# Batch norm in halves of the columns with its first tile alone, a reordered head of the edge pass, and fewer identity turns in three gaps, in a four-layer GNN kernel

### What does this kernel compute?

```python
def pre(x): return jnp.maximum(_layernorm(x, axis=-1), 0.0)
def mish(x): return x * jnp.tanh(jax.nn.softplus(x))

# layer 0: edge pass, then node pass; x is 10000 x 512, 5000 edges, edge_attr is 5000 x 64
edge_feat = jnp.concatenate([h[src], h[dst], edge_attr], axis=-1)
m = mish(mish(edge_feat @ W1 + b1) @ W2 + b2)
agg = jax.ops.segment_sum(m, dst, num_segments=n)
u = mish(jnp.concatenate([h, agg], axis=-1) @ W3 + b3)
x = x + layernorm(h + u @ W4 + b4) * gamma + beta

# layer 1, h = pre(x), with loops added to the edges: three times
z = h @ W[l].T
agg = jax.ops.segment_sum(z[src] * norm[:, None], dst, num_segments=N) + b[l]
mean = jnp.mean(agg, axis=0)
var = jnp.mean((agg - mean) ** 2, axis=0)
h = jax.nn.relu(gamma[l] * (agg - mean) * jax.lax.rsqrt(var + BN_EPS) + beta[l])
...
# layer 2: x + three GCN layers of pre(x); layer 3: x + relu([h, mean of neighbours] @ W + b)
```

### What does the change do?

Edge pass: the first load of W1 is cut in three (source rows, then the destination rows after the fourth gather has landed, then attributes), W2 is loaded ahead of the late setup, and the splits, norms and gathers of group 0 are reordered to follow those pieces. For groups 1 and 2 the first two turns and their splits move up into the end of the W1 product of the group before. The one-hot tables are built for 5 tiles in one instruction, eight times. The high part of W3b is split at the end of group 1 and the low part in four pieces in group 2. Batch norm: statistics of four tiles are taken three tiles sooner, those of the last part are ordered so that the last tile comes at the end, and aggregation, power, scale and bias go in two halves of the columns; tile 0 is applied alone and split, and tiles 1 to 3 after it. `keep_warm` goes from 120, 120 and 104 to 80, 80 and 76 turns. Counts of semaphores follow. Blank lines of the diff are dropped, and removed lines that the kernel above shows are cut in two places.

```diff
-        def prepare(dve, k):
...
+        def prepare(dve, b):
+            ks, n = slice(b * n_grp, (b + 1) * n_grp), (n_grp + 2) * b - (b > 0)
+            def spread(col, size):
+                return col[:, ks].rearrange("p (k o) -> p k o", o=1).to_broadcast([P, n_grp, size])
+            def lanes(size):
+                return iota_row[:, 0:size].rearrange("p (o a) -> p o a", o=1).to_broadcast([P, n_grp, size])
+            dve.tensor_tensor(of_tile[:, ks, :], lanes(NTT), spread(tile_f, NTT), ALU.is_equal).then_inc(s_prep, 1)
+            dve.tensor_tensor(of_node[:, ks, :], lanes(P), spread(node_f, P), ALU.is_equal).then_inc(s_prep, 1)
+            n += 2
+            for k in range(b * n_grp, (b + 1) * n_grp):
+                if k > 0:
+                    dve.wait_ge(s_prep, n)
+                    dve.tensor_tensor(earlier[:, k, :], earlier[:, k - 1, :], of_tile[:, k - 1, :],
+                                      ALU.add).then_inc(s_prep, 1)
+                    n += 1
...
             setup_sync(sp)
+            sp.dma_start(w1_raw[:, 0:KC, :], chunks(a[L0 + "W1"][0:D, :])).then_inc(S("W1wide_wl"), 16)
             sp.wait_ge(s_const, 7)
-            sp.dma_start(w1_raw[:, 0:2 * KC, :], chunks(a[L0 + "W1"][0:2 * D, :])).then_inc(S("W1wide_wl"), 16)
-            sp.dma_start(w1_raw[0:DE, 2 * KC, :], a[L0 + "W1"][2 * D:2 * D + DE, :]).then_inc(S("W1wide_wl"), 16)
+            sp.wait_ge(*at_dma("Erows", 3, 16))
+            sp.dma_start(w1_raw[:, KC:2 * KC, :], chunks(a[L0 + "W1"][D:2 * D, :])).then_inc(S("W1_dst"), 16)
+            sp.dma_start(w1_raw[0:DE, 2 * KC, :], a[L0 + "W1"][2 * D:2 * D + DE, :]).then_inc(S("W1_attr"), 16)
             for g in range(2):
                 attr_load(sp, g)
+            sp.dma_start(w_raw[:, :, :], chunks(a[L0 + "W2"])).then_inc(S("W2wl"), 16)
             setup_sync_late(sp)
-            sp.dma_start(w_raw[:, :, :], chunks(a[L0 + "W2"])).then_inc(S("W2wl"), 16)
...
-            edge_gather(pool, 0)
+            edge_gather(pool, 0, 0, 7)
             edge_pow(pool, 0, 0)
+            edge_gather(pool, 0, 7, 8)
+            edge_gather(pool, 1, 0, 3)
             edge_pow(pool, 0, 1)
+            edge_gather(pool, 1, 3, 8)
             setup_pool_late(pool)
-            edge_gather(pool, 1)
...
+                        elif g < 2 and c == 8:
+                            edge_turn(pe, g + 1, 0)
                         edge_w1(pe, g, c)
                         if g == 1 and c >= 5:
                             ranks_tensor(pe, 2 * (c - 5))
                             ranks_tensor(pe, 2 * (c - 5) + 1)
+                if g < 2:
+                    edge_turn(pe, g + 1, 1)
...
-                    if j >= 2 and g + 1 < EG:
+                    if j >= 2 and 2 <= g < EG - 1:
                         edge_turn(pe, g + 1, j - 2)
...
-            act.wait_ge(*at("W1wide_wl", 32))
-            split_hi(act, "W1", wa_hi, w1_raw, 0, WC)
-            for i in range(8):
+            act.wait_ge(*at("W1wide_wl", 16))
+            split_hi(act, "W1", wa_hi, w1_raw, 0, KC)
+            for i in range(4):
                 edge_norm(act, 0, i)
             edge_z_scalar(act, 0, 0)
             edge_z_scalar(act, 0, 1)
...
                     edge_mish(act, 1, 0, 0, 0)
                     edge_mish(act, 1, 0, 0, 1)
                 for c in range(WC):
-                    if c + 2 < WC:
+                    if c + 2 < WC and not (g == 2 and c == 0):
                         edge_z_scalar(act, g, c + 2)
+                    if g == 0 and c == 0:
+                        for i in range(4):
+                            edge_norm(act, 0, 4 + i)
+                    if g == 0 and c == 1:
+                        act.wait_ge(*at("W1_dst", 16))
+                        split_hi(act, "W1", wa_hi, w1_raw, KC, KC)
+                        act.wait_ge(*at("W1_attr", 16))
+                        split_hi(act, "W1", wa_hi, w1_raw, 2 * KC, 1)
                     if g >= 1:
                         if c < 6:
                             edge_mish(act, 1, g - 1, 1 + c // 2, c % 2)
...
                     if g == 0 and c == 3:
                         act.wait_ge(*at("W2wl", 16))
                         split_hi(act, "W2", wc_hi, w_raw, 0, KC)
-                    if g == 0 and c == 8:
+                    if g < 2 and c == 8:
+                        edge_z_scalar(act, g + 1, 0)
+                    if g == 1 and c == 8:
                         act.wait_ge(*at("W3bwl", 16))
                         split_hi(act, "W3b", wd_hi, w_raw, 0, KC)
+                if g < 2:
+                    edge_z_scalar(act, g + 1, 1)
                 for o in range(4):
                     if g >= 1:
                         edge_mish(act, 2, g - 1, o, 0)
                         edge_mish(act, 2, g - 1, o, 1)
                 if g == EG - 1:
                     break
+                if g == 1:
+                    edge_z_scalar(act, 2, 2)
                 for j in range(4):
                     if g >= 2:
                         edge_out(act, g - 2, j)
                     edge_norm(act, g + 1, 4 + j)
                     if g >= 1 and j < 2:
                         edge_mish(act, 1, g, 0, j)
-                    if j >= 2:
+                    if j >= 2 and g >= 2:
                         edge_z_scalar(act, g + 1, j - 2)
...
-            for i in range(8):
+            for i in range(4):
                 edge_stats(dve, 0, i)
-                if i == 4:
-                    edge_shift(dve, 0, 0)
             split_lo(dve, "W1", wa_hi, wa_lo, w1_raw, 0, 2)
+            edge_shift(dve, 0, 0)
+            for i in range(4, 8):
+                edge_stats(dve, 0, i)
+            edge_z_vector(dve, 0, 0)
+            edge_z_vector(dve, 0, 1)
             edge_shift(dve, 0, 1)
             setup_vector_late(dve)
-            edge_z_vector(dve, 0, 0)
-            edge_z_vector(dve, 0, 1)
             ready = 0
             for g in range(EG):
                 for c in range(WC):
...
                         edge_shift(dve, g + 1, 0)
                     if g == 0 and c == 3:
                         split_lo(dve, "W2", wc_hi, wc_lo, w_raw, 0, KC)
-                    if g == 0 and c == 8:
-                        split_lo(dve, "W3b", wd_hi, wd_lo, w_raw, 0, KC)
-                    if g < 2:
-                        for _ in range(3):
-                            if ready < ET and not (g == 1 and c >= 5):
-                                prepare(dve, ready)
-                                ready += 1
+                    if g == 2 and c % 2 == 1:
+                        split_lo(dve, "W3b", wd_hi, wd_lo, w_raw, c // 2, 1)
+                    if g == 0 and 2 <= c < 8 or g == 1 and c < 2:
+                        prepare(dve, ready)
+                        ready += 1
+                    if g < 2 and c == 8:
+                        edge_z_vector(dve, g + 1, 0)
                     if g == 1 and c >= 5:
                         ranks_vector(dve, 2 * (c - 5))
                         ranks_vector(dve, 2 * (c - 5) + 1)
...
                     edge_shift(dve, g + 1, 1)
                 for o in range(4):
                     edge_v(dve, 1, g, o)
+                if g < 2:
+                    edge_z_vector(dve, g + 1, 1)
                 if g >= 1:
                     edge_clip(dve, 1, g, 0)
                     edge_clip(dve, 1, g, 1)
...
                         if o >= 1:
                             edge_u(dve, 2, g - 1, o - 1)
                     edge_u(dve, 2, g - 1, 3)
-                if g + 1 < EG:
+                if 2 <= g < EG - 1:
                     edge_z_vector(dve, g + 1, 0)
                     edge_z_vector(dve, g + 1, 1)
                 if g == 0:
                     edge_clip(dve, 1, 0, 0)
                     edge_clip(dve, 1, 0, 1)
-            assert ready == ET
+            assert ready == ET // n_grp
...
-            pool.wait_ge(*at(p_ + "bn", KC + 1))
-            pool.tensor_tensor(bn_rs[:, :], bn_rs[:, :], minus_half[:, 0:KC], ALU.pow).then_inc(S(p_ + "bnp"), 1)
+            for h, ready in ((0, 3), (1, 6)):
+                hs = slice(2 * h, 2 * h + 2)
+                pool.wait_ge(*at(p_ + "bn", ready))
+                pool.tensor_tensor(bn_rs[:, hs], bn_rs[:, hs], minus_half[:, hs], ALU.pow).then_inc(S(p_ + "bnp"), 1)
...
         def moments(dve, l, q, c):
             p_, cs = f"A{l}", slice(c * P, (c + 1) * P)
-            if q < NQ - 1:
-                dve.wait_ge(*at(p_ + "kev", 4 * q + 4))
-                dve.bn_stats(st_all[:, c, q, :], kept[:, group(q), cs]).then_inc(S(p_ + "kst"), 1)
-            else:
-                dve.wait_ge(*at(p_ + "kev", NT))
-                dve.bn_stats(st_all[:, c, q, :], kept[:, 4 * q:full_nt, cs]).then_inc(S(p_ + "kst"), 1)
+            dve.wait_ge(*at(p_ + "kev", 4 * q + 4))
+            dve.bn_stats(st_all[:, c, q, :], kept[:, group(q), cs]).then_inc(S(p_ + "kst"), 1)
+        def last_moments(dve, l):
+            p_, q = f"A{l}", NQ - 1
```

(94 more changed lines are left out.)

### What does the profiler show before the change?

The page is one execution under the profiler, slowest core; times in us unless marked ns, Lnnn a source line. Parts: engine busy times, 40 slices in busy tenths (PEclk is TensorE's granted clock), DMA queues, the critical chain, the costliest instruction groups (busy, mean ns, idle before and its releaser), DMA issues.

```text
span 3802.4 us, 54292 instructions
## 1 busy us (share of the span) xinstructions
PE 3685.4 (97%) x18013; PEld 2945.2 (77%) x18013; DVE 2874.3 (76%) x5486; ACT 2200.5 (58%) x3594; POOL 1508.4 (40%) x1747
## 2 busy tenths in 40 slices
PE   6899998999999998999999999999999999999999
PEld 5788876777777775688578768888888887887887
DVE  7666656999999986844864497776777997886777
ACT  4676675555555555644754486764444444665444
POOL 3343104565656655300610162222224665664222
PEclk9999999999999999999999999999999999999999
DMA  3243332333333326522422345663334664333333
GB/s 119 61 126 120 104 123 77 94 94 94 94 94 94 94 79 213 164 97 97 145 88 97 112 141 190 220 217 108 109 108 141 181 179 137 109 108 104 110 108 104
DMA packets 270984, 461.58 MB, mean 121 GB/s; under 512 B 65090, under 2 KB 75714, under 8 KB 270706
## 3 DMA queue, kind: packets, MB, share of 16 engines
q1 hardware_dynamic: 212466, 354.90, 27.7%
q0 software_dynamic: 58240, 103.18, 10.1%
HBM read 298.06 MB, written 243.48 MB: 142 GB/s over the span
## 4 chain that ended last, share of the span: by engine, by line
PE 87%; DVE 4%; issue 3%; DMA 3%; ACT 2%; POOL 1%; POOLq 0%; SPq 0%; ACTq 0%; DVEq 0%
PE acc L635 19%; PE acc L637 19%; PE acc L636 19%; PE tps L642 7%; PE yps L1534 2%; PE acc L822 2%; PE acc L824 2%; PE acc L823 2%; PE acc L1452 2%; PE yps L1538 1%; PE yps L1537 1%; DVE st_all L1638 1%; DMA rr<-table,slot_src 1%; POOL rr L627 1%; PE yps L642 1%
## 5 line engine op out<-in xcount | busy, mean ns | idle before, releaser
L635 PE MATMUL acc<-w_hi,kz_lo 128*128 128x512 f32 x2212 | 901.5, 408 | 1.4 <-DVE kz_lo L1554 1.4
L637 PE MATMUL acc<-w_hi,kz_hi 128*128 128x512 f32 x2212 | 868.4, 393 | 0.0
L636 PE MATMUL acc<-w_lo,kz_hi 128*128 128x512 f32 x2212 | 865.5, 391 | 0.0
L627 POOL DMA_INDIRECT rr<-table,slot_src x395 | 407.8, 1032 | 857.5 <-issue 539.6
L1559 ACT ACTIVATE kz_hi<-tps 128x512 fp32r<-128x512 f32 x395 | 236.6, 599 | 629.7 <-PE tps L642 629.5
L637 PEld LDWEIGHTS acc<-w_hi,kz_hi 128*128 128x128 f32 x2212 | 416.9, 188 | 92.4
L636 PEld LDWEIGHTS acc<-w_lo,kz_hi 128*128 128x128 f32 x2212 | 418.8, 189 | 76.4
L635 PEld LDWEIGHTS acc<-w_hi,kz_lo 128*128 128x128 f32 x2212 | 418.1, 189 | 76.5 <-DVE kz_lo L1554 1.3
L1544 DVE SCALAR_TENSOR_TENSOR kept<-yps,dinv,kept 128x512 f32<-128x512 f32 x474 | 353.7, 746 | 97.9 <-PE yps L1534 52.1
L642 PEld LDWEIGHTS tps<-ident,kept 128*128 128x128 f32 x1580 | 196.5, 141 | 159.2 <-DVE kept L1544 91.0
L1211 POOL TENSOR_TENSOR ln_rs<-ln_mv,minus_half 128x1 f32<-128x1 f32 x237 | 131.8, 556 | 387.0 <-DVE ln_mv L1207 386.9
(11 more groups left out here) (293 smaller groups left out, 9003.5 us busy)
## 6 DMA issues: line engine op xcount, KB each, us to landing
table<-tb SPq DMA_DIRECT2D x316, 256.0 KB, 3.3
table<-kept SPq DMA_DIRECT2D x158, 256.0 KB, 2.0
x_d<-y_buf SPq DMA_DIRECT2D x79, 256.0 KB, 3.3
table<-tb_buf SPq DMA_DIRECT2D x79, 256.0 KB, 3.5
kept<-table SPq DMA_DIRECT2D x79, 256.0 KB, 4.2
rr<-x_d SPq DMA_DIRECT2D x79, 256.0 KB, 2.9
x_d<-kept SPq DMA_DIRECT2D x79, 256.0 KB, 3.2
x_in<-x_d SPq DMA_DIRECT2D x79, 256.0 KB, 3.2
```

What stands on the lines that cost most here:

```text
L627: return pool.indirect_dma_start(dest, None, table[:, :], bass.IndirectOffsetOnAxis(ap=col, axis=0), bounds_check=table.shape[0] - 1, oob_ ...
L635: pe.matmul(y, lo[:, cs], wh[:, w_at + c, :], start=open_ and c == 0, stop=False)
L636: pe.matmul(y, hi[:, cs], wl[:, w_at + c, :], start=False, stop=False)
L637: last = pe.matmul(y, hi[:, cs], wh[:, w_at + c, :], start=False, stop=close and c == KC - 1)
```

### What were the times without the change?

| what | value |
|---|---|
| median of 3 runs | 3803.68 us |
| profiled execution, its own time | 3804.12 us |
| span of its trace | 3802.4 us |
| TensorE (PE) busy | 3685.4 us, 97% |
| VectorE (DVE) busy | 2874.3 us, 76% |
| ScalarE (ACT) busy | 2200.5 us, 58% |
| GpSimd (POOL) busy | 1508.4 us, 40% |
| share of PE in the chain that ended last | 87% |
| mean granted clock of TensorE | 0.989 |

### Did it help?

Change in run time: -0.48%.

The changed kernel takes 3784.42 us, the median of 5 runs (3782.37 to 3792.65), against 3803.68 us (3800.89 to 3805.92, now 5 runs, with the median of the first 3): 19.3 us less, a ratio of 0.9952 with a 95% interval of 0.9941 to 0.9962. Its profiled execution has a span of 3780.7 us, against 3802.4 us. That execution is the fastest of the five, so the two traces differ by 21.7 us.

A forecast was written before the change was run, and what follows sets the result against it. TensorE, busy 97% of the span, was taken to bound the kernel; about 22 us from the head of the edge pass and 9 to 10 us from batch norm gave 3772 us, range 3762 to 3784.

The forecast's parts named there:

- the reordered head of the edge pass: Start of the edge pass: shorter TensorE waits for low parts, an earlier first product and fewer slow products, about 22 us.
- Batch norm: Three gaps: earlier statistics about 2 us, halves 0.5, one tile first 1.5, second tile waits 1; 9 to 10 in all.
- The head start: Edge group 0: W1 in pieces and fewer early norms start the first product about 4 us earlier; 2 us counted.
- The wait ahead of group 1: Before group 1's products: moving W3b's 5.30 us load and making turns early removes one of two waits, about 18 us together.
- The wait ahead of group 2: Before group 2's products: making its first two turns and splits early removes the other long wait, about 18 us together.
- The clock: Edge pass, products behind the waits: they ran slowly, 0.43 us each at 132.82 us; 2 us allowed for that.

The follow-up runs named there:

- narrow row statistics: The changed kernel with row statistics of groups 1 and 2 taken over the first 64 of 512 columns; 3785.42 us, ratio 0.9945.

### Why was the prediction wrong?

The direction was right; the size was not. 3772 us were predicted, 31.7 us less, and 19.3 us were measured (3784.4 us, just above the upper bound of 3784). Two of the five runs lie inside the range, but the miss in the edge pass is large. The main cause: the reordered head of the edge pass was taken for 22 us and gave 12.5 us in the trace, because in group 0 VectorE, which builds the one-hot tables, is what TensorE waits for, and the change leaves VectorE almost as much to do there. With 0.47 us taken from each of its row statistics, the last chunk of group 0 came 2.3 us sooner. So 9.5 of the 12.4 us that are missing lie in the edge pass; of the rest, about 1 us lies in batch norm.

**Batch norm: about right.** It was said that each of three gaps saves about 3 us, 9 to 10 in all. Identity turns to first product took 9.8 us instead of 13.6 us in the two dense stages, the second tile then waited 0.5 us, and each of these two stages became 3.0 us shorter (225.6 us instead of 228.6 us) in every trace with the change. The third gap brought about 2.3 us, since its second tile waited 1.7 us for ScalarE. That is 8.3 us; with batch norm's part alone the kernel took 3796.1 us against 3805.5 us, 9.5 us less. The 80 turns ended 0.9 us ahead of the first product, and that product's successors followed each other by 0.23 us, the higher level of the clock.

**The head start: net 2 us predicted, none measured.** The first product did start 3.4 us sooner (25.09 us). VectorE's queue ate it: a chunk of W1 that carries a table group takes 4.4 us on it (two tables in 1.3 us, five sums in 1.1 us, two low parts and one statistic), above TensorE's 3.2 us, and tables now begin at chunk 2 with five tiles a chunk where they were three a chunk from chunk 0. VectorE even stood idle for 1.9 and 1.1 us before that. The last chunk of group 0 started at 54.66 us, against 54.54 us before. With the narrow row statistics it started at 52.40 us; that is the evidence that VectorE's work sets it. Building five tiles' tables at once saved VectorE nothing: a tile costs 0.48 us with its sum, before and after.

**The wait ahead of group 1: about 9 us predicted, 3.7 us measured.** This is the step that failed. The prediction took the 5.30 us load of W3b for what stood in front of group 1, as the chain had it. But before the change VectorE worked on tables and row statistics all through that load; it then stood idle for 0.7 us, until ScalarE had split the first high part, and took 2.5 us for the split of W3b's low part. In the changed kernel VectorE is still building tables until 61.2 us, when the load (issued at 54.1 us, 5.6 us long) has landed anyway; with the split of W3b put back, the first product of group 1 came 2.7 us later, which is the split's own 2.49 us. Behind the tables stand the low part and the four evictions of the banks (2.65 us), which every group needs and which the prediction left out: TensorE waited 3.8 and 2.1 us. With two table groups moved into group 1 its first product came at 60.44 us, 4.3 us sooner, and all of it was lost again before W2 (104.3 us against 103.9 us), since group 1 had no room for them either. The wait was a share of VectorE's work, not of a late load, and moving tables between the two groups brought nothing.

**The wait ahead of group 2: about 9 us predicted, 8.3 us measured, the slow products included.** The first two turns of group 2 now come ahead of W2, and so the W1 product follows W2 at once, at 116.84 us, where TensorE had waited 8.9 us. No run takes the early turns out alone, so their worth is read from the traces. After two chunks TensorE waited 3.5 us for ScalarE's norms, which stood behind sixteen functions of mish. With the norms put first that wait became 1.4 us, so it is real and was not seen.

**The clock: 2 us allowed, none shown.** After most waits the matmuls follow each other by 0.43 us, the lower level of 1.2 GHz, then by 0.23 us, that of 2.4 GHz. Up to 140 us there were 37 such slow products before and 31 after, 6 times 0.2 us. But with batch norm's part alone, where the edge pass has the code of before, there were 48. So 1.2 us is less than what the same code varies by, and the 12.5 us of the edge pass are good to about 2 us. The granted clock of 58 to 104 us was 0.89 before and 0.92 after; TensorE still stopped in that stretch.

The sum: of the 3.4 us at the first product nothing is left at the last chunk of group 0 (-0.1); then 3.7, 0.6 in group 1 and 8.3 give 12.5 us. With 8.3 us for batch norm that is 20.8 us, against 21.7 us between the two traces. The medians differ by 19.3 us. Why the other runs of the changed kernel took 1.6 to 10.3 us more than the profiled one is open: with equal code, the stages behind the edge pass vary by some 4 us between traces, and no run here isolates it. One piece of it shows: of the 100 identity turns ahead of A0, 16 or 17 followed each other by 0.21 us instead of 0.11 us in five of the seven traces and none in the other two (the kernel before, and the one with the split of W3b put back), which is 1.7 us behind a stop of 3.05 to 3.09 us in all seven.

### What carries over to other kernels?

When a wait on the critical path ends with a load, and the engine that needs it is almost fully busy in that stage, add up that engine's work between two points that can't move (here the first product and the last table) before counting the wait as gain: here taking the late load out only uncovered the next piece of work. A busy share of 90% alone does not make that engine the bound: in group 1 less work on VectorE brought 0.4 us. The reorder paid where the engines had slack, as ahead of group 2, and there the next queue in line (norms behind mish) has to be read too. And trust the start times of a few fixed instructions over the whole time: they told effects of 2 to 4 us that the run-to-run spread of 3790 us hides.

### What did the runs show of the hardware that was not expected?

After the same short stop, the number of slow products differs from run to run. Ahead of the first W2 product TensorE waited 1.6 to 2.0 us and then 2.1 us in every trace. Behind it 12 products followed each other by 0.43 us in the kernel before and 14 with batch norm's part alone, which has the same code there. In the changed kernel they were 6, and in its four variants 14 (two table groups moved later), 7 (norms first), 11 (the split of W3b put back) and 13 (narrow row statistics). At about 0.2 us each, that is up to 1.6 us that no edit explains; the medians hold it as spread. The Trainium skill, "TensorE: Matmul & The Clock Gate", Part 1, says that the number of cold matmuls at the start of one kernel varies from run to run; these traces show the same behind a stop, with 6 to 14 of them. Waits of the same length need not be followed by any: behind the 3.5 us wait in group 2 it was 8, 11, 0 and 11 in four traces.

The power of GpSimd took 1.05 us for 4 columns and 0.73 and 0.70 us for 2 (timelines of batch norm before and after), so two halves cost 0.4 us more than one whole, but the first half came back while VectorE still aggregated the second. The four applications of tile 0 alone (128 columns each) took 1.65 us together, against 2.93 us for four tiles: a quarter of the elements for more than half of the time. By its instructions, 0.48 us for 128 columns stand against 0.80 us for 512, which leaves some 0.37 us that do not grow with the columns (an estimate from these two). The Trainium skill, "VectorE: DVE Perf Modes", the section on the TRN2 errata, says that instructions of VectorE and ScalarE with sources in SBUF pay a fixed extra per instruction that weighs less the larger the operand; these two durations agree with a fixed part, and do not show how much of it is that extra.
